# Bias of two expert stages: from matrix products to values that ScalarE and VectorE write into PSUM ahead of the products

## Chip, cores and metric

One core of one Trainium2 chip. The time is the device time of the whole program in microseconds; lower is better. Three runs of the kernel before gave 1727.47, 1729.02 and 1733.06 us (median 1729.02). One more execution was profiled.

## What is computed

The reference runs four layers on 8 x 256 tokens of width 256 (2048 rows). Each layer adds a cross-attention and then a feed-forward to the residual. The feed-forwards of layers 1 and 2 are mixtures of 8 experts, of which each token takes the 2 with the largest logits:

```python
def _L1_ffn_ref(x, Wr, W1, b1, W2, b2):          # layer 2: the same with 512 hidden columns
    logits = x_flat @ Wr
    w, ind = jax.lax.top_k(logits, K)            # K = 2 of E = 8
    w = jax.nn.softmax(w, axis=-1)
    ...
        h = jax.nn.gelu(x_flat @ W1e + b1e, approximate=False)
        y = h @ W2e + b2e
        return (acc + ce[:, None] * y, None)
```

Layer 1 has 1024 hidden columns, layer 2 has 512. Layers 0 and 3 have other feed-forwards and are touched by the change at two places only, named below.

## The kernel before

The kernel has one instruction stream per engine, written out by hand, and semaphores between them. Every engine takes its stream in order. PE is TensorE, DVE VectorE, ACT ScalarE, POOL GpSimd, and SP is the queue that issues most DMAs; POOL issues DMAs too.

**The expert stage** (`sparse` on PE, ACT and DVE, from line 989, 1384 and 1989; POOL from line 645; layers 1 and 2). A router and `plan` (line 1871) sort the 4096 pairs of token and expert by expert, each expert padded to tiles of 128 rows. There is room for `NT` = 39 tiles and all 39 are computed. With the given inputs the reference's router fills 36: experts 0 to 7 take 6, 6, 4, 5, 2, 6, 4, 3 tiles in layer 1 and 6, 4, 7, 4, 3, 4, 4, 4 in layer 2; the last three tiles hold no rows and are run with expert 7's weights. `plan` writes for every tile its expert (`table[0]`) and the offset of its weight slot (`table[1]`), for every expert the last of its tiles (`upto_e`), and the row numbers for the gathers (`idx`).

Each tile takes five steps. `a`: transpose the gathered rows (PE), copy as `xh` (ACT), take the rest as `xl` (DVE). `b`: products with W1 into PSUM, in halves of 512 columns, two in layer 1 and one in layer 2; then GELU (ACT). Each fp32 product is three products of high and low parts (lines 1026 to 1028, `xh`, `xl`, weights `whi`, `wlo`). `d`: transpose the GELU's result (PE, line 1037), copy as `hh` (ACT), the rest as `hl` (DVE). `e`: products with W2 into bank 5 (lines 1049 to 1051), copied out as `yo` (DVE, line 2023) and stored to `ys` in DRAM by SP.

The streams are staggered. In turn i PE does `d(i-1), b(i), a(i+1), e(i-1)`; ACT does `hh(i-1), GELU(i), xh(i+1)`; DVE does `hl(i-1)`, a cast, `xl(i+1)`, `yo(i-1)`.

**The biases before.** Line 1023 opens each half of `b` with a product of a 0/1 matrix `of_e` with the table `b1s`, and line 1046 opens `e` with `of_e` times `b2t`. `of_e` is written per tile by DVE's cast (line 2008), which reads a register from `table[0]` and waits for `split_done`, the semaphore that says that this expert's weights are split. `split_biases` (line 1978) makes `b1s` and `b2t` once per stage.

**The weights.** Experts use two slots in turn. POOL's `split(e)` (line 648) waits until all tiles of expert e-2 are done, writes `whi` (line 654), then `wlo` (line 656), then `reload(e)` issues the two loads of expert e+2. Between the splits POOL issues the gathers of later input tiles: 16 behind `split(2)`, 5 behind `split(3)`.

**Behind the stage** POOL waits until all 39 tiles are stored, then issues 64 gathers over both layers, 32 in each (line 691; eight in flight), and DVE adds them to the residual (line 2054).

**Layer 0.** DVE waits for `tri` and `iotas` (lines 427, 428 on SP; `later_in`) before it starts on the attention (line 1711).

Of the kernel before, what the change touches and what calls it, by code (L numbers as in the profile page):

```python
# [25 lines left out]
F32 = mybir.dt.float32  # L26
# [33 lines left out]
RING = 4096  # L60
W0 = KC * 9 * P + 9 * D
# [20 lines left out]
def _columns():  # L82
    at = 0
    for name, n in [("gate", 8), ("bq1", 2), ("bk1", 2), ("bq3", 2), ("bk3", 2), ("gamma_l", 2), ("gamma_h", 2),
                    ("b1_0", 9), ("norm_w", 2), ("conv_w", 24), ("conv_b", 8),
                    ("low16", 1), ("expert16", 1), ("part", 1)]:
        COLS[name] = (at, n)
        at += n
    return at
# [5 lines left out]
def build(nc, io, upto=8):  # L95

    ctx = ExitStack()
    with ctx:
# [38 lines left out]
        table = sb("table", [1, 2, NT], I32)  # L137
        upto_e = sb("upto_e", [1, 8], I32)
        is_e = sb("is_e", [P, NT], F32R)
# [66 lines left out]
        of_e = sb("of_e", [P, 4, P], F32R, fs)  # L206
# [6 lines left out]
        b1f = sb("b1f", [P, 8 * P], F32, fs)  # L213
        b1s = sb("b1s", [P, 8 * P], F32R, fs)
        b2g = sb("b2g", [P, D], F32, fs)
        b2t = sb("b2t", [P, D], F32R, fs)
# [23 lines left out]
        bh = hn[:].bitcast(F32R)  # L240
# [14 lines left out]
        def probs_at(t, h):  # L255

            return probs[:, 2 * (t % 2) + h, :] if t % 4 < 2 else probs2[:, 2 * (t % 2) + h, :]

# [44 lines left out]
        bias_v, split_hi, split_done, late_in = sem("bias_v"), sem("split_hi"), sem("split_done"), sem("late_in", 3)  # L303
# [37 lines left out]
        def rows_of(n, r, g):  # L341

            return parts[n][:, DH * r:DH * r + DH].rearrange("h d c t -> (d c) h t")[:, :, g * 512:(g + 1) * 512]

# [14 lines left out]
        def _(sp):  # L359
# [34 lines left out]
            for l in lo_l:  # L394
# [60 lines left out]
                if l in (1, 2):  # L455
                    sp.wait_ge(xo_done[l], B)
                    sp.dma_start(b1f[:, 0:NJ[l] * P], io[f"b1_{l}"]).then_inc(bias_in, 16)
                    sp.dma_start(b2g[:], io[f"b2_{l}"]).then_inc(bias_in, 16)
# [45 lines left out]
        def _(pool):  # L504
# [55 lines left out]
            for l in lo_l:  # L560
# [58 lines left out]
                if l == 0 and ffn(0):  # L619
# [15 lines left out]
                    pool.wait_ge(bias_in, 16)  # L635
# [9 lines left out]
                if l in (1, 2) and ffn(l):  # L645
                    n = 2 * KC * NJ[l] * P

                    def split(e):
# [37 lines left out]
                    pool.wait_ge(ys_out[0], 16 * ((NT + 1) // 2) * l)  # L686
                    pool.wait_ge(ys_out[1], 16 * (NT // 2) * l)
# [9 lines left out]
        def _(pe):  # L697
# [291 lines left out]
            def sparse(l):  # L989
# [26 lines left out]
                def b(i, q, off):  # L1016
                    p = q % 2
                    pe.wait_ge(xl_done, n0 + i + 1)
                    pe.wait_ge(e_done, n0 + i + 1)
                    for h in range(nh):  # L1020
                        if not (isinstance(i, int) and n0 + i == 0):
                            pe.wait_ge(gelu_done, h0 + nh * i - nh + h + 1 if not (isinstance(i, int) and i == 0) else h0)
                        pe.matmul(PS[:, 1 + h, :], of_e[:, q, :], b1s[:, h * 512:(h + 1) * 512], start=True, stop=False)  # L1023
                        for c in range(KC):
                            w = ds(off + (c * nj * P + h * 512), 512)
                            pe.matmul(PS[:, 1 + h, :], xh[:, p, c, :], hi[:, w], start=False, stop=False)  # L1026
                            pe.matmul(PS[:, 1 + h, :], xl[:, p, c, :], hi[:, w], start=False, stop=False)  # L1027
                            mm = pe.matmul(PS[:, 1 + h, :], xh[:, p, c, :], lo[:, w], start=False, stop=(c == KC - 1))  # L1028
# [12 lines left out]
                def e(i, q, off):  # L1041
                    pe.wait_ge(hl_done, h0 + nh * i + nh)
                    if not (isinstance(i, int) and n0 + i == 0):
                        pe.wait_ge(yo_done, n0 + i)
                    o = PS[:, 5, 0:D]
                    pe.matmul(o, of_e[:, q, :], b2t[:], start=True, stop=False)
                    for j in range(nj):
                        w = ds(off + (KC * nj * P + j * D), D)
                        pe.matmul(o, hh[:, j, :], hi[:, w], start=False, stop=False)  # L1049
                        pe.matmul(o, hl[:, j, :], hi[:, w], start=False, stop=False)  # L1050
                        mm = pe.matmul(o, hh[:, j, :], lo[:, w], start=False, stop=(j == nj - 1))  # L1051
# [12 lines left out]
                mm.then_inc(idx_mm, 1)  # L1064
                pe.wait_ge(hot_done, 2 * l)
# [4 lines left out]
                pe.wait_ge(bias_v, 4 * l)  # L1070
# [3 lines left out]
                a(1, 1, 1)  # L1074

# [145 lines left out]
        def _(act):  # L1221
# [162 lines left out]
            def sparse(l):  # L1384
# [15 lines left out]
                def b(i):  # L1400
                    for h in range(nh):
                        act.wait_ge(hid_mm, h0 + nh * i + h + 1)
                        nc.scalar.activation(hn[:, h * 512:(h + 1) * 512], PS[:, 1 + h, :], ACT.Gelu).then_inc(gelu_done, 1)  # L1403
# [7 lines left out]
                b(0)  # L1411
                a(1, 1)

                def turn(i):
                    d(i - 1)
                    if i < NT:
                        b(i)
# [4 lines left out]
                with act.Fori(0, (NT - 5) // 2) as k:  # L1422
                    for q in range(2):
                        i = 2 * k + q + 3
                        d(i - 1)
                        b(i)
# [89 lines left out]
        def _(dve):  # L1516
# [174 lines left out]
            def project(l):  # L1691

                if l == 0:
# [17 lines left out]
                    dve.wait_ge(later_in, 32)  # L1711
# [159 lines left out]
            def plan(l):  # L1871
# [18 lines left out]
                dve.wait_ge(pos_mm, l)  # L1890
# [80 lines left out]
                ts(upto_e[:], upto[0:1], 1.0 + (NT + 1) * (l - 1), None, ALU.add)  # L1971
                ts(is_e[:], of, col("expert16"), None, ALU.is_equal).then_inc(tables, 1)
# [4 lines left out]

            def split_biases(l):

                n = NJ[l] * P  # L1980
                dve.wait_ge(bias_in, 16 + 32 * l)
                for r, (v, h, o) in enumerate(((b1f[:, 0:n], bh[:, 0:n], b1s[:, 0:n]), (b2g[:], bh[:, 0:D], b2t[:]))):
                    nc.vector.tensor_copy(h, v).then_inc(bias_v, 1)
                    dve.wait_ge(bias_v, 4 * (l - 1) + 2 * r + 1)
                    nc.vector.scalar_tensor_tensor(o, h.bitcast(F32), col("low16"), v, ALU.mult, ALU.add
                                                   ).then_inc(bias_v, 1)
                    dve.wait_ge(bias_v, 4 * (l - 1) + 2 * r + 2)

            def sparse(l):
# [15 lines left out]
                def b(i, q):  # L2005
# [19 lines left out]
                b(0, 0)  # L2025
                a(0, 0)
                b(1, 1)
                a(1, 1)

                def turn(i):  # L2030
                    d(i - 1)
                    if i + 1 < NT:
                        b(i + 1, (i + 1) % 4)
                        a(i + 1, (i + 1) % 2)
                    e(i - 1, (i - 1) % 2, (i - 1) // 2 + 1)
                turn(1)
                turn(2)
                n = (NT - 4) // 4
                with dve.Fori(0, n) as k:
                    for q in range(4):  # L2040
                        i = 4 * k + q + 3
# [250 lines left out]
```

## Time and profile before

| | |
|---|---|
| runs | 1727.47, 1729.02, 1733.06 us; median 1729.02 |
| profiled execution, its own time | 1729.14 us |
| span, first to last instruction | 1727.3 us |
| TensorE's mean granted clock | 0.915 of full speed |
| busy: PE, DVE, ACT, POOL | 1389.8, 1089.7, 735.0, 640.4 us |
| busy share of the span | 80, 63, 43, 37% |

The busy shares are means over stages with different limits. The profile has a row per instruction with its start, its length and what ended the idle time before it; the rows used are in a section of their own.

### The profile page before, as it was taken

What the parts mean: (1) busy time and instruction counts of PE and PEld (TensorE: products, weight loads), DVE (VectorE), ACT (ScalarE), POOL (GpSimd) and SP (SyncE); (2) the same over time, 40 slices, a digit from 0 to 9 for tenths busy, and PEclk for the clock granted to TensorE, in tenths of its full rate; (3) what the DMA queues carried; (4) which work ended last, traced back from release to release, by engine and by line L of the source; (5) the groups of instructions that cost most, each with busy time, mean ns of one, the idle gap of its engine ahead of it and who ended that gap; (6) DMA issues with size and microseconds to landing.
All of it is one profiled execution on the core that took longest, in us unless ns stands there. A gap on an engine that the chain in (4) does not pass through costs nothing.

```text
span 1727.3 us, 29346 instructions
## 1 busy us (share of the span) xinstructions
PE 1389.8 (80%) x9799; PEld 998.5 (58%) x9800; DVE 1089.7 (63%) x2366; ACT 735.0 (43%) x1458; POOL 640.4 (37%) x681
## 2 busy tenths in 40 slices
PE   1499949997997499997998599937999766995876
PEld 1255528974665288887895255616878533554333
DVE  6266664345886725545536578685655566869787
ACT  2155545423885233332331178723344224872332
POOL 4463242012741127655305474104862544622000
PEclk9999979998999699998999779977999986998988
DMA  8996320059972212532014999122451596930001
GB/s 271 229 173 85 41 86 1 1 162 214 122 95 95 86 50 85 167 110 79 30 59 155 253 112 125 26 83 74 141 191 61 160 239 115 131 39 1 0 13 37
DMA packets 142797, 181.23 MB, mean 105 GB/s; under 512 B 21632, under 2 KB 110592, under 8 KB 142656
## 3 DMA queue, kind: packets, MB, share of 16 engines
q0 software_dynamic: 77472, 94.96, 32.6%
q1 hardware_dynamic: 65216, 84.81, 15.0%
q8 instruction: 69, 1.13, 0.3%
q14 instruction: 40, 0.33, 0.1%
HBM read 120.96 MB, written 50.07 MB: 99 GB/s over the span
## 4 chain that ended last, share of the span: by engine, by line
PE 57%; DVE 21%; DMA 8%; issue 5%; POOL 4%; ACT 3%; SPq 1%; DVEq 0%; POOLq 0%; ACTq 0%
PE PS L878 7%; PE PS L818 7%; PE PS L853 3%; DVE nm L1731 3%; PE PS L1051 3%; PE PS L1049 3%; PE PS L1050 3%; PE PS L1026 3%; PE PS L1027 3%; PE PS L1028 3%; PE PS L1037 2%; DMA stack<-mt 2%; PE PS L828 2%; DVE xng L1605 2%; PE PS L1023 2%
## 5 line engine op out<-in xcount | busy, mean ns | idle before, releaser
L1731 DVE TENSOR_REDUCE nm<-PS 128x2 f32<-128x512 f32 x512 | 336.6, 682 | 133.5 <-PE PS L818 56.1
L818 PE MATMUL PS<-stack 48*128 48x256 f32 x1024 | 141.9, 358 | 79.3 <-DVE nm L1731 38.8
L558 POOL DMA_DIRECT2D stack<-mt x128 | 71.3, 557 | 296.3 <-ACT mt L1317 294.0
L818 PEld LDWEIGHTS PS<-stack 48*128 48x128 f32 x1024 | 85.3, 206 | 165.5 <-DVE nm L1731 85.8
L1308 ACT ACTIVATE probs<-PS 128x512 f32<-128x512 f32 x256 | 138.9, 595 | 56.7 <-PE PS L861 31.7
L1308 ACT ACTIVATE xng<-PS 128x512 f32<-128x512 f32 x256 | 138.9, 595 | 48.7 <-PE PS L861 30.9
L1403 ACT ACTIVATE hn<-PS 128x512 f32<-128x512 f32 x117 | 70.0, 598 | 148.9 <-PE PS L1028 148.9
L1050 PE MATMUL PS<-whi,hl 128*128 x468 | 132.1, 282 | 0.0
L1049 PE MATMUL PS<-whi,hh 128*128 x468 | 132.1, 282 | 0.0
L1051 PE MATMUL PS<-wlo,hh 128*128 x468 | 132.0, 282 | 0.0
L1408 ACT ACTIVATE hh<-PS 128x512 fp32r<-128x512 f32 x117 | 65.8, 596 | 152.9 <-PE PS L1037 152.9
L853 PE MATMUL PS<-stack 49*128 49x256 f32 x1024 | 113.8, 300 | 5.0 <-DMA stack<-mt 2.0
L654 POOL TENSOR_TENSOR whi<-wslot,zero 128x4096 fp32r<-128x4096 f32 (+1 forms) x12 | 63.7, 5310 | 143.7 <-PE PS L1051 143.7
L2008 DVE CAST of_e<-is_e 128x128 fp32r (+1 forms) x78 | 90.4, 1159 | 26.8 <-POOL wlo L656 16.0
L691 POOL DMA_INDIRECT wslot<-ys_sorted,pos x64 | 61.6, 962 | 121.8 <-DMA ys_sorted<-yo 97.9
L2014 DVE TENSOR_TENSOR hl<-PS,hh 128x512 fp32r<-128x512 f32 x117 | 77.2, 687 | 41.7 <-ACT hh L1408 41.6
L1027 PE MATMUL PS<-whi,xl 128*128 x234 | 94.4, 403 | 0.0
L1026 PE MATMUL PS<-whi,xh 128*128 x234 | 94.2, 403 | 0.0
L1028 PE MATMUL PS<-wlo,xh 128*128 x234 | 94.0, 402 | 0.0
L853 PEld LDWEIGHTS PS<-stack 49*128 49x128 f32 x1024 | 84.6, 197 | 15.2 <-issue 10.2
L710 PE MATMUL PS<-ident,xng 128*128 128x128 f32 x192 | 33.5, 336 | 72.5 <-DVE xng L1605 58.9
L1049 PEld LDWEIGHTS PS<-whi,hh 128*128 128x128 f32 x468 | 89.3, 191 | 0.0
(293 smaller groups left out, 3401.5 us busy)
## 6 DMA issues: line engine op xcount, KB each, us to landing
stack<-qk_parts POOLq DMA_DIRECT2D x128, 256.0 KB, 4.2
qk_parts<-stack SPq DMA_DIRECT2D x32, 512.0 KB, 5.0
qk_parts<-q_parts SPq DMA_DIRECT2D x32, 512.0 KB, 7.6
stack<-qk_parts POOLq DMA_DIRECT2D x128, 128.0 KB, 3.8
wslot<-W_dram POOLq DMA_DIRECT2D x16, 1024.0 KB, 7.1
ys_sorted<-yo SPq DMA_DIRECT2D x78, 128.0 KB
wide<-ctxT_dram SPq DMA_DIRECT2D x16, 512.0 KB, 7.9
wslot<-W_dram POOLq DMA_DIRECT2D x16, 512.0 KB, 5.5
```

Source lines behind the costliest of these rows:

```text
L818: mm = pe.matmul(PS[:, (2 * t + h) % 3, qt * S:(qt + 1) * S], q[rows, qt * P:(qt + 1) * P], kk[rows], start=(l > 0 or qt == 0), stop=(l > ...
L853: mm = pe.matmul(PS[:, 3 + (2 * t + h) % 3, kt * S:(kt + 1) * S], kk[rows, kt * P:(kt + 1) * P], q[rows], start=(l > 0 or kt == 0), stop=( ...
L878: mm = pe.matmul(PS[32 * strip:32 * strip + 32, 6, 0:S], vpad[:, 2 * b + kt, (DH + 1) * head:(DH + 1) * head + 32], probs_at(t, h)[:, kt * ...
L1026: pe.matmul(PS[:, 1 + h, :], xh[:, p, c, :], hi[:, w], start=False, stop=False)
L1027: pe.matmul(PS[:, 1 + h, :], xl[:, p, c, :], hi[:, w], start=False, stop=False)
L1028: mm = pe.matmul(PS[:, 1 + h, :], xh[:, p, c, :], lo[:, w], start=False, stop=(c == KC - 1))
L1049: pe.matmul(o, hh[:, j, :], hi[:, w], start=False, stop=False)
L1050: pe.matmul(o, hl[:, j, :], hi[:, w], start=False, stop=False)
L1051: mm = pe.matmul(o, hh[:, j, :], lo[:, w], start=False, stop=(j == nj - 1))
L1308: nc.scalar.activation(probs_at(t, h), PS[:, 3 + (2 * t + h) % 3, :], ACT.Exp, scale=SCALE).then_inc(exp_done, 1)
L1731: nc.vector.tensor_reduce(nm[:, j % 2, at:at + 2], PS[:, (2 * t + h) % 3, :].rearrange("p (q n) -> p q n", q=2), AX.X, ALU.max, negate=Tru ...
L2008: nc.vector.tensor_copy(of_e[:, q, :], is_e[:, ds(i, 1)].bitcast(F32).broadcast_to([P, P])).then_inc(e_done, 1)
```

## The change

The bias products and `of_e`, `is_e`, `b1s`, `b2t`, `split_biases` go. Every expert's biases are loaded into SBUF as full tiles, the same row on all 128 partitions, in two slots (`bb`): 656 KB per expert in layer 1 (1280 columns), 393 KB in layer 2 (768 columns). ACT writes the first bias into PSUM ahead of `b` (`pre`, one instruction per half), into banks 1, 2 or 6, 7 for even and odd tiles; DVE writes the second into bank 5 ahead of `e`, behind `yo` of the tile before. The products then add to what is there. Five products at the head of the stage prepare the banks. The loads for experts 0 and 1 are issued on POOL ahead of the stage, those of experts 2 to 7 inside `split`, between `whi` and `wlo`, and `wlo` waits for them. ACT's `pre(i+1)` reads two registers from `table`, waits for `split_done` of its expert, and stands ahead of `GELU(i)`. POOL's gathers behind the stage wait for the last tile with rows instead of the 39th (`stored_e`, worked out by five small DVE instructions in `plan`). `ys` is filled once from `ctx` in layer 0, by a DMA ahead of `tri` and `iotas` on SP, and DVE waits for it as well.

```diff
@@ SP, layer 0
+                    sp.dma_start(ys[2 * T:], io["ctx"][0:NT * P - 2 * T, :]).then_inc(later_in, 16)
                     sp.dma_start(tri[:], io["tri"]).then_inc(later_in, 16)
                     sp.dma_start(iotas[:], io["iotas"]).then_inc(later_in, 16)
...
@@ DVE, layer 0
-                    dve.wait_ge(later_in, 32)
+                    dve.wait_ge(later_in, 48)
...
@@ POOL
+                    def load_biases(e):
+                        nc.gpsimd.dma_start(biases(l, e), io[f"b_{l}"][e * P:(e + 1) * P, :]).then_inc(bias_in, 16)
...
                         nc.gpsimd.tensor_tensor(wh, w, zero[:].broadcast_to([P, n]), ALU.add).then_inc(split_hi, 1)
+                        load_biases(e)
                         pool.wait_ge(split_hi, SPLITS * (l - 1) + 2 * CUTS + e - 1)
+                        pool.wait_ge(bias_in, 16 * (EXPERTS * (l - 1) + e + 1))
                         nc.gpsimd.tensor_tensor(wl, w, wh.bitcast(F32), ALU.subtract).then_inc(split_done, 1)
...
+                    pool.wait_ge(xo_done[l], B)
+                    for e in range(2):
+                        load_biases(e)
...
-                    pool.wait_ge(ys_out[0], 16 * ((NT + 1) // 2) * l)
-                    pool.wait_ge(ys_out[1], 16 * (NT // 2) * l)
+                    for p in range(2):
+                        pool.wait_ge(ys_out[p], pool.value_load(stored_e[0:1, p:p + 1], min_val=64, max_val=16 * (NT + 1)))
+                        nc.gpsimd.tensor_tensor(gone[:, p:p + 1], zero[:], zero[:], ALU.add)
...
@@ PE, b and e
-                    pe.wait_ge(e_done, n0 + i + 1)
                     for h in range(nh):
-                        if not (isinstance(i, int) and n0 + i == 0):
-                            pe.wait_ge(gelu_done, h0 + nh * i - nh + h + 1 if not (isinstance(i, int) and i == 0) else h0)
-                        pe.matmul(PS[:, 1 + h, :], of_e[:, q, :], b1s[:, h * 512:(h + 1) * 512], start=True, stop=False)
+                        pe.wait_ge(pre_done, h0 + nh * i + h + 1)
...
-                        pe.wait_ge(yo_done, n0 + i)
+                    pe.wait_ge(e_done, n0 + i + 1)
                     o = PS[:, 5, 0:D]
-                    pe.matmul(o, of_e[:, q, :], b2t[:], start=True, stop=False)
...
@@ PE, head of the stage
+                for bank in (1, 2, 5):
+                    pe.matmul(PS[:, bank, :], in_row[:, 0, :], in_row[:, 0:4, :].rearrange("p j n -> p (j n)"), start=True, stop=True)
...
                 b(0, 0, offs[0])
                 a(1, 1, 1)
+                pe.wait_ge(idx_done, 2 * l)
+                for bank in (6, 7):
+                    mm = pe.matmul(PS[:, bank, :], xh[:, 0, 0, :], hi[:, 0:512], start=True, stop=True)
+                mm.then_inc(pos_mm, 1)
...
@@ ACT
+                def pre(i, p):
+
+                    off = act.value_load(table[0:1, 2, ds(i, 1)], min_val=0, max_val=BIAS)
+                    act.wait_ge(split_done, act.value_load(table[0:1, 0, ds(i, 1)], min_val=1, max_val=2 * EXPERTS))
+                    for h in range(nh):
+                        if not (isinstance(i, int) and i < 2):
+                            act.wait_ge(gelu_done, h0 + nh * i - 2 * nh + h + 1)
+                        nc.scalar.activation(PS[:, hid_bank(p) + h, :], bb[:, ds(off + (D + h * 512), 512)], ACT.Identity).then_inc(pre_done, 1)
...
                         d(i - 1)
-                        b(i)
+                        pre(i + 1, q)
+                        b(i, 1 - q)
                         a(i + 1, q)
...
@@ DVE
-                    dve.wait_ge(split_done, dve.value_load(table[0:1, 0, ds(i, 1)], min_val=1, max_val=2 * EXPERTS))
-                    nc.vector.tensor_copy(of_e[:, q, :], is_e[:, ds(i, 1)].bitcast(F32).broadcast_to([P, P])).then_inc(e_done, 1)
+                    off = dve.value_load(table[0:1, 2, ds(i, 1)], min_val=0, max_val=BIAS)
+                    if not (isinstance(i, int) and n0 + i == 0):
+                        dve.wait_ge(yo_done, n0 + i)
+                    nc.vector.tensor_copy(PS[:, 5, 0:D], bb[:, ds(off, D)]).then_inc(e_done, 1)
...
                         d(i - 1)
-                        b(i + 1, q)
-                        a(i + 1, q % 2)
-                        e(i - 1, q % 2, 2 * k + q // 2 + 2)
+                        a(i + 1, q)
+                        e(i - 1, q, k + 2)
+                        pre(i)
```

## Rows read from the trace of the kernel before

**Rows 1.** Groups by line, ACT's GELU: count, busy us, mean ns, idle before it.

```profile
L1403 ACT ACTIVATE hn<-PS 128x512 f32<-128x512 f32 x117 | 70.0, 598 | 148.9 <-PE PS L1028 148.9
```

**Rows 2.** Timeline, PE, one turn in layer 1: start us, length us, engine, line.

```profile
641.53 0.39 PE L1023 MATMUL PS<-b1s,of_e 128*128 128x512 f32 x1
...
641.76 0.40 PE L1026 MATMUL PS<-whi,xh 128*128 x1
```

**Rows 3.** Timeline, DVE, the stage of layer 1.

```profile
624.62 0.42 DVE L2023 COPY yo<-PS 128x256 f32<-128x256 f32 x1 [1.81 <-PE PS L1051]
...
653.85 0.42 DVE L2023 COPY yo<-PS 128x256 f32<-128x256 f32 x1 [1.81 <-PE PS L1051]
...
663.52 6.58 DVE L2008 CAST of_e<-is_e 128x128 fp32r x1
...
677.46 0.42 DVE L2023 COPY yo<-PS 128x256 f32<-128x256 f32 x1 [1.91 <-PE PS L1051]
...
793.82 0.42 DVE L2023 COPY yo<-PS 128x256 f32<-128x256 f32 x1 [1.92 <-PE PS L1051]
...
911.84 0.42 DVE L2023 COPY yo<-PS 128x256 f32<-128x256 f32 x1 [3.34 <-PE PS L1051]
```

**Rows 4.** Timeline, POOL: two splits, and an attention step with a DMA issue.

```profile
768.22 7.01 POOL L654 TENSOR_TENSOR whi<-wslot,zero 128x4096 fp32r<-128x4096 f32 x1 [19.94 <-PE PS L1051]
775.31 8.81 POOL L656 TENSOR_TENSOR wlo<-wslot,whi 128x4096 fp32r<-128x4096 f32 x1
...
1013.08 1.29 POOL L552 TENSOR_TENSOR x_res<-x_res,bob 128x512 f32<-128x512 f32 x1
1014.32 0.57 POOL L531 DMA_DIRECT2D stack<-ones_rows_dram  x1
...
1305.05 3.60 POOL L654 TENSOR_TENSOR whi<-wslot,zero 128x2048 fp32r<-128x2048 f32 x1 [9.09 <-PE PS L1051]
1308.73 4.61 POOL L656 TENSOR_TENSOR wlo<-wslot,whi 128x2048 fp32r<-128x2048 f32 x1
```

**Rows 5.** Windows of 2 us in a stall: PE, PEld, DVE, ACT, POOL busy, clock, DMA, GB/s.

```profile
780.00:782.00 2.00, 0.00 (x0) 0.00 (x0) 0.00 (x0) 0.00 (x0) 2.00 (x1) 0.50 0.00 0
...
788.00:790.00 2.00, 2.00 (x7) 1.59 (x7) 0.00 (x0) 0.60 (x1) 0.00 (x0) 0.67 1.04 399
```

**Rows 6.** Timeline, the stage of layer 2, DVE and PE.

```profile
1190.39 0.42 DVE L2023 COPY yo<-PS 128x256 f32<-128x256 f32 x1 [0.24 <-PE PS L1051]
...
1236.13 0.69 DVE L2014 TENSOR_TENSOR hl<-PS,hh 128x512 fp32r<-128x512 f32 x1 [0.54 <-ACT hh L1408]
...
1237.00 0.23 DVE L2008 CAST of_e<-is_e 128x128 fp32r x1 [0.18 <-issue]
...
1237.25 0.28 PE L1049 MATMUL PS<-whi,hh 128*128 x1
...
1238.56 0.28 PE L1051 MATMUL PS<-wlo,hh 128*128 x1
...
1238.98 0.42 DVE L2023 COPY yo<-PS 128x256 f32<-128x256 f32 x1
...
1348.63 0.42 DVE L2023 COPY yo<-PS 128x256 f32<-128x256 f32 x1 [1.91 <-PE PS L1051]
```

**Rows 7.** POOL's transfers: line 516's landing, groups by line, page part 6.

```profile
DMA to landing us min/median/max: 4.1/5.5/8.6
...
L516 POOL DMA_DIRECT2D wslot<-W_dram x16 | 11.9, 743 | 62.3 <-DVE wlo L1799 53.8 <-DVE x_res L2054 6.9 <-POOL wlo L656 1.6
...
L664 POOL DMA_INDIRECT late<-x_tokens,idx x14 | 13.5, 966 | 4.0 <-issue 4.0
...
stack<-mt POOLq DMA_DIRECT2D x128, 4.0 KB, 2.5
```

**Rows 8.** The critical chain, layer 0 (start us, length us).

```profile
51.74 13.44 DMA iotas<-iotas_dram
```

**Rows 9.** Groups by line, DVE's sums behind the stages.

```profile
L2054 DVE SCALAR_TENSOR_TENSOR x_res<-wslot,gt,x_res 128x256 f32<-128x256 f32 x64 | 30.0, 479 | 7.3 <-DMA wslot<-ys_sorted,pos 3.9 <-DVE x_res L2054 0.5
```

More of the change, by code:

```diff
@@ L136, in build @@
         tile_e = sb("tile_e", [P, 3, NT])
-        table = sb("table", [1, 2, NT], I32)
+        table = sb("table", [1, 3, NT], I32)
         upto_e = sb("upto_e", [1, 8], I32)
-        is_e = sb("is_e", [P, NT], F32R)
+        gone = sb("gone", [P, 2])
+        filled = sb("filled", [1, 2], F32)
+        stored_e = sb("stored_e", [1, 2], I32)
         iotas = sb("iotas", [P, P])
@@ L1410, in sparse @@
                 a(0, 0)
-                b(0)
+                act.wait_ge(idx_mm, 2 * l)
+                act.wait_ge(tables, l)
+                act.wait_ge(bias_in, 16 * (EXPERTS * (l - 1) + 2))
+                pre(0, 0)
+                b(0, 0)
                 a(1, 1)
+                act.wait_ge(pos_mm, 2 * l)
+                pre(1, 1)
                 def turn(i):
                     d(i - 1)
+                    if i + 1 < NT:
+                        pre(i + 1, (i + 1) % 2)
                     if i < NT:
-                        b(i)
+                        b(i, i % 2)
                     if i + 1 < NT:
@@ L1970, in plan @@
                 ts(table[0:1, 1, :], odd[0:1], float(RING), None, ALU.mult)
-                ts(upto_e[:], upto[0:1], 1.0 + (NT + 1) * (l - 1), None, ALU.add)
-                ts(is_e[:], of, col("expert16"), None, ALU.is_equal).then_inc(tables, 1)
+                ts(table[0:1, 2, :], odd[0:1], float(BIAS), None, ALU.mult)
+                ts(upto_e[:], upto[0:1], 1.0 + (NT + 1) * (l - 1), None, ALU.add).then_inc(tables, 1)
+                then(ts(filled[:, 1:2], upto[0:1, 7:8], 0.5, -0.25, ALU.mult, ALU.add))
+                then(ts(filled[:, 1:2], filled[:, 1:2], MAGIC, -MAGIC, ALU.add, ALU.add))
+                then(tt(filled[:, 0:1], upto[0:1, 7:8], filled[:, 1:2], ALU.subtract))
+                for p, n in enumerate(((NT + 1) // 2, NT // 2)):
+                    ts(stored_e[:, p:p + 1], filled[:, p:p + 1], 16.0, 16.0 * n * (l - 1), ALU.mult, ALU.add)
                 dve.wait_ge(idx_mm, 2 * l)
@@ L2024, in sparse @@
                 dve.wait_ge(tables, l)
-                b(0, 0)
+                dve.wait_ge(bias_in, 16 * (EXPERTS * (l - 1) + 2))
                 a(0, 0)
-                b(1, 1)
+                pre(0)
                 a(1, 1)
@@ L2032, in turn @@
                     if i + 1 < NT:
-                        b(i + 1, (i + 1) % 4)
                         a(i + 1, (i + 1) % 2)
                     e(i - 1, (i - 1) % 2, (i - 1) // 2 + 1)
+                    if i < NT:
+                        pre(i)
                 turn(1)
                 turn(2)
-                n = (NT - 4) // 4
+                n = (NT - 4) // 2
                 with dve.Fori(0, n) as k:
-                    for q in range(4):
-                        i = 4 * k + q + 3
+                    for q in range(2):
+                        i = 2 * k + q + 3
                         d(i - 1)
-                        b(i + 1, q)
-                        a(i + 1, q % 2)
-                        e(i - 1, q % 2, 2 * k + q // 2 + 2)
-                for i in range(4 * n + 3, NT + 1):
+                        a(i + 1, q)
+                        e(i - 1, q, k + 2)
+                        pre(i)
+                for i in range(2 * n + 3, NT + 1):
                     turn(i)
@@ L2214, in _ @@
                 if l in (1, 2):
-                    split_biases(l)
                     route(l)
@@ L2248, in layout @@
         *[columns(a["L3_ffn_conv_w"][:, 0, tap]) for tap in range(3)], columns(a["L3_ffn_conv_b"]),
-        np.where(np.arange(P) // 8 == 1, -1.0, 0.0).astype(np.float32).reshape(P, 1),
-        (np.arange(P) % 8).astype(np.float32).reshape(P, 1),
         np.arange(P, dtype=np.float32).reshape(P, 1),
```

64 lines of the change are left out of this document (26 added, 38 removed).

## The prediction, made before the changed kernel was timed

> **What bounds the kernel now.** I read the page first: PE is the busiest engine at 80% of the span and also leads the chain of work that ended last. But the busy share is a mean over stages, so I went to the two expert stages, which the change rewrites. In the groups by line, ACT's GELU sat idle 148.9 us, all of it waiting for PE's products [rows 1]: in the stages ACT follows PE. Then the timeline. In layer 1 four undisturbed turns end 29.23 us apart, 7.31 us each, with PE's products back to back [rows 3]. Two things break that beat. First, while POOL splits weights, DVE's cast of `of_e` is held: one took 6.58 us, and the three turns around that split took 23.61 us, 1.68 us more than three beats [rows 3]. Second, a split can be late: expert 4 has two tiles, and from the start of the split for expert 5 to the end of those two tiles 25.60 us pass [rows 3, 4], 10.98 us more than two beats. Then the windows in that stall: PE's granted clock is down to 0.50 (1.2 GHz) by 780 us, and still at a mean of 0.67 in the window from 788 to 790, though PE had restarted soon behind the split's end at 784.1 us [rows 4, 5]. Some 4 us at half speed cost about 2 us. So the stages are bound by PE, broken by POOL.
>
> **What the change takes from PE.** From the start of a bias product of 512 columns to the next product 0.23 us pass [rows 2]. A turn in layer 1 loses two of these and one of 256 columns, at half of it: 0.58 us, so 6.73 us remain. Over 37 turns that is 21.5 us less. The cast goes too. In its place DVE writes a seed, the bias that goes into PSUM ahead of the products, from SBUF. Every timed DVE operation with an operand in PSUM that fell beside a split ran at its own length; so I take the seed as not held: five splits (the sixth is the late one) times 1.68 us, 8.4 us less.
>
> **What it adds to a split.** The bias load of experts 2 to 7 stands between `whi` and `wlo` on POOL, and `wlo` waits for it. Does POOL issue it while `whi` still runs? In the attention a DMA issue stands behind a tensor operation that takes 1.29 us from 1013.08, and it starts at 1014.32, where the operation ends [rows 4]. So the load begins behind `whi`. What it takes to land no row shows. The first weight load of a pair lands in 4.1 us at best, which is the smaller one, 512 KB; a transfer of 4 KB from POOL takes 2.5 us [rows 7]; bytes pass at 399 GB/s in a busy window [rows 5]. From 4.1 us, and with 0.1 us until POOL goes on, I take 3.9 us for 393 KB in layer 2 and 4.4 us for 656 KB in layer 1. Bounds: 3.5 and 4.1 us (2.5 us and the bytes), and 5.5 us, the median of rows 7. A split then takes 7.0 + 0.1 + 4.4 + 8.8 = 20.3 us in layer 1 and 3.6 + 0.1 + 3.9 + 4.6 = 12.2 us in layer 2.
>
> **Who waits.** ACT's `pre(i+1)` waits for the split and stands ahead of `GELU(i)`, so behind it hang GELU(i), `xh(i+1)`, DVE's `xl` and `yo`, and PE's `d(i)`. Before, only DVE's cast hung there and PE could still run `d(i)`. Behind the split's end come one or two seeds, a GELU (0.6 us each [rows 1]) and some 0.2 us: 2.0 us in layer 1, 1.4 us in layer 2. PE reaches `d` of the last tile of an expert with n tiles n-1 turns after the split starts. So the stall is split + 2.0 (or 1.4) - (n-1) turns. The split starts when the expert two before is done and POOL is free: behind `split(2)` lie 16 gathers at 0.97 + 0.28 = 1.25 us and two issues of 0.74 us, 21.5 us; behind `split(3)` five gathers, 7.8 us [rows 7].
>
> Layer 1, from the end of expert 0, turns of 6.73 us. `split(2)` is covered by six tiles. `split(3)` starts at 20.3 + 21.5 = 41.8, so PE may go on at 64.1 and would be there at 60.6: 3.5 us. `split(4)`, over five tiles, and `split(6)`, over six, are covered. `split(5)` over two tiles: 22.3 - 6.7 = 15.6 us. `split(7)` over four: 2.1 us. Together 21.2 us, plus 2 us of clock for each of the two longer ones, 25.2 us, against 10.98 us before: 14.2 us more. Layer 1 in all: -21.5 - 8.4 + 14.2 = **-15.7 us**.
>
> Layer 2: from the first to the last output 158.24 us pass before, over 38 turns [rows 6]. The new turn is not PE's: a register read and a wait put 0.87 us between the starts of `hl` and the cast [rows 6], and the seed has the same read. From the last product of `e` to `yo` 0.42 us, read 0.87, seed 0.42 (as `yo`), `hl` 0.69, back to PE 0.14 (as the other way, 0.42 less the product's 0.28), the run of `e` 1.31 us [rows 6]: 3.85 us. ACT's two reads per turn make a second chain of that length; I take 3.95 us. Bounds: 3.5 (PE's own) and 4.3 us (a read unhidden). 38 turns: 150.1 us. The stalls by the same rule (13.6 us from a split's start to PE): `split(2)` over four tiles 1.8; `split(3)`, which starts at 33.7 behind the gathers, over seven tiles 6.0; `split(4)`, from 53.7, over four 4.2; `split(5)` over three 5.7; `split(6)` and `split(7)` 1.7 each: 21.1 us, and 2 us of clock for the three longer ones. 150.1 + 21.1 + 6.0 = 177.2, so **+19.0 us**. With the bounds of the turn alone +13 to +25.
>
> **Other edits.** At the head of each stage the first tile's products wait for two register reads and a seed, the second's for the prepared banks as well: 1.7 + 0.6 us less the cast and its read, 1.1 us, and some 0.8 us for the second; 2 us per stage, **+4.0** (bounds 0 and 8). `split_biases` on DVE costs nothing today, as DVE then waits for PE's router. In layer 0 DVE waits for `iotas`, which is on the chain until 65.2 us [rows 8]. The fill of `ys`, 0.92 MB, is issued ahead of it on SP: 2.3 us at 399 GB/s [rows 5], **+2.3** (bounds 0 and 13.4, a transfer there [rows 8]). The earlier gathers: three empty tiles, over 10 us, are ample to issue the first eight, but DVE waits only 3.9 us for gathers over both layers [rows 9], since the next layer's keys stand ahead of its sums: **-3.9**. The first two bias loads of a stage hide behind the router and the plan; POOL's new wait for the attention's end is behind it too.
>
> **Sum:** -15.7 + 19.0 + 4.0 + 2.3 - 3.9 = +5.7 us on the profiled execution's 1729.14 us (span 1727.3): 1734.8, say **1735 us**. That execution lies 0.1 us from the median of the runs.
>
> **Rivals.** *Small prices (faster or the same).* Loads land at the lower bounds and the register reads hide, so layer 2 turns in 3.5 us: layer 1 -16.7, layer 2 +9.4, sum -4.9: **1724**. Against it: the 0.87 us of rows 6. The Trainium skill (DMA: Bandwidth & Descriptors, Anatomy of one DMA) gives 2.0 us plus the bytes at 436 GB/s for a POOL-issued load, by which I estimate 2.9 and 3.5 us; with them in place of my landings the sum would be about 1726. The 4.1 us of rows 7 for 512 KB are longer than the 3.2 us of that fit, so I stay with the rows.
>
> *The load is hidden (faster).* If POOL's queue issues it at the start of `whi`, `whi` covers it. Then only expert 4's short run stalls PE in layer 1 (17.9 - 6.7 + 2), -27.7 us, and layer 2 stalls 2.9 us, -5.2 us: -30.5 with the rest, **1699**. The place is POOL between lines 654 and 656. It decides from a landing 0.6 us shorter per split on, where the sum changes sign (about 10 us of the sum hang on each us). Against it: rows 4.
>
> *The seed is held as the cast was (slower).* Then the 8.4 us stay, and in layer 2 about 8 us (158.24/38 = 4.16 against 3.95 a turn): **1751**. For it: the seed reads SBUF, as the cast did, and no row shows a DVE operation from SBUF to PSUM. Against it, the Trainium skill (SBUF — State Buffer, Who interferes with whom) says that only an operation in a two-port mode or with two SBUF inputs shares POOL's port; the trace's copies out of PSUM agree with it, at 0.42 us [rows 3].
>
> *The gathers come no earlier.* If `stored_e` lets POOL go only at the last store, 3.9 us stay: **1739**.
>
> **Chances.** Forecast 0.41, small prices 0.23, hidden load 0.15, held seed 0.14, gathers 0.07. About 0.3%, 5.2 us, is what a measurement can tell from no change. The forecast's own spread, 1728 to 1744, gives 0.25 slower and 0.16 the same; small prices 0.10 faster and 0.13 the same; hidden load all faster; held seed all slower; gathers 0.06 slower, 0.01 the same. Faster 0.25, same 0.30, slower 0.45. The range, 1712 to 1756, takes in the held seed and a landing at 5.5 us (some 14 us more), and leaves out the hidden load.
>
> **What would show it.** Right: no bias products, turns of 6.7 us in layer 1; a gap of 4 to 4.5 us between `whi` and `wlo` in every split; ACT's seed waiting for `wlo`, with PE idle 4 us and more at two or three changes of expert in layer 2; the first gathers three tiles before the stage's end. Wrong: bias transfers that overlap `whi`; layer 2 without new stalls; seeds of several us beside a split; DVE starting layer 0 at 65 us as before.

## The result, and the profile after

Ten runs of the changed kernel gave a median of 1739.64 us (1735.99 to 1745.86), ten of the kernel before 1728.67 us. The ratio is 1.0063, 95% interval [1.0048, 1.0079]: the change costs 11 us, and 5.7 were forecast. The profiled execution took 1739.11 us (span 1737.2 us, clock 0.914), 9.97 us more than that of before. The outputs `yo` cut the two executions into the same five stretches:

| stretch | before, us | after, us | difference |
|---|---|---|---|
| start to the first `yo` of layer 1 | 617.32 | 624.46 | +7.14 |
| stage of layer 1, first to last `yo` | 294.52 | 284.02 | -10.50 |
| to the first `yo` of layer 2 | 278.55 | 277.31 | -1.24 |
| stage of layer 2, first to last `yo` | 158.24 | 175.89 | +17.65 |
| to the end of the device time | 380.51 | 377.43 | -3.08 |

The rows of these cuts, DVE's timeline of the kernel after (they answer to [rows 3] and [rows 6]):

```profile
624.46 0.42 DVE L2053 COPY yo<-PS 128x256 f32<-128x256 f32 x1 [1.69 <-PE PS L1057]
631.19 0.42 DVE L2053 COPY yo<-PS 128x256 f32<-128x256 f32 x1 [1.69 <-PE PS L1057]
...
658.13 0.42 DVE L2053 COPY yo<-PS 128x256 f32<-128x256 f32 x1 [1.52 <-PE PS L1057]
...
908.48 0.42 DVE L2053 COPY yo<-PS 128x256 f32<-128x256 f32 x1 [3.31 <-PE PS L1057]
...
1185.79 0.42 DVE L2053 COPY yo<-PS 128x256 f32<-128x256 f32 x1 [0.64 <-PE PS L1057]
...
1361.68 0.42 DVE L2053 COPY yo<-PS 128x256 f32<-128x256 f32 x1 [1.86 <-PE PS L1057]
```

From the second row to the third four turns pass: 26.94 us, 6.73 each, where it was 7.31. So PE got its 0.58 us a turn, and 37 turns give 21 us. Layer 1 still gained only 10.5 us, so much was given back inside the stage. The groups by line say to whom:

```profile
L1423 ACT ACTIVATE PS<-bb 128x512 f32 x117 | 67.2, 596 | 108.2 <-issue 54.9 <-POOL wlo L666 53.2
...
L1049 PE MATMUL PS<-ident,hn 128*128 128x128 f32 x468 | 67.0, 281 | 35.2 <-ACT hn L1428 31.8 <-issue 3.2
...
L666 POOL TENSOR_TENSOR wlo<-wslot,whi 128x4096 fp32r<-128x4096 f32 (+1 forms) x12 | 81.2, 6769 | 47.7 <-DMA bb<-b_dram 47.7
```

Read them from the bottom. POOL's `wlo` stood idle 47.7 us in twelve splits, all of it for the bias load: 4.0 us each. ACT's first bias write (L1423) waited 53.2 us for `wlo`. PE's transposes of the GELU's result, the step `d`, waited 31.8 us for ACT, in a place where it had waited 0.3 us before the change:

```profile
L1037 PE MATMUL PS<-ident,hn 128*128 128x128 f32 x468 | 64.9, 275 | 2.4 <-issue 1.9 <-ACT hn L1403 0.3
```

POOL's timeline shows one split of each layer:

```profile
765.88 7.00 POOL L662 TENSOR_TENSOR whi<-wslot,zero 128x4096 fp32r<-128x4096 f32 x1 [10.10 <-PE PS L1057]
772.85 0.57 POOL L654 DMA_DIRECT2D bb<-b_dram  x1
777.15 8.80 POOL L666 TENSOR_TENSOR wlo<-wslot,whi 128x4096 fp32r<-128x4096 f32 x1 [3.73 <-DMA bb<-b_dram]
...
1256.93 0.78 POOL L521 DMA_DIRECT2D wslot<-W_dram  x1
1257.67 0.85 POOL L524 DMA_DIRECT2D wslot<-W_dram  x1
1258.49 3.66 POOL L662 TENSOR_TENSOR whi<-wslot,zero 128x2048 fp32r<-128x2048 f32 x1
1262.03 0.61 POOL L654 DMA_DIRECT2D bb<-b_dram  x1
1268.03 4.59 POOL L666 TENSOR_TENSOR wlo<-wslot,whi 128x2048 fp32r<-128x2048 f32 x1 [5.38 <-DMA bb<-b_dram]
```

The load is issued when `whi` ends, in every split, as forecast from [rows 4]. From the end of `whi` to the start of `wlo` the six splits of layer 1 lost 4.3 to 5.6 us (mean 5.0), those of layer 2 3.3 to 5.9 us (mean 4.0). The first split shown is the one for expert 5. PE's and ACT's timelines behind it:

```profile
786.16 1.12 ACT L1423 ACTIVATE PS<-bb 128x512 f32 x2 [18.82 <-POOL wlo L666]
...
787.21 1.06 ACT L1428 ACTIVATE hn<-PS 128x512 f32<-128x512 f32 x2
787.92 1.97 PE L1049 MATMUL PS<-ident,hn 128*128 128x128 f32 x8 [15.42 <-ACT hn L1428]
```

ACT waits for `wlo` to end at 785.95 us, writes two biases, runs two GELUs, and PE goes on 2.0 us behind the split's end after 15.42 us of nothing. The windows there give the clock (us; busy us of PE, PEld, DVE, ACT, POOL; granted clock; DMA share; GB/s):

```profile
776.00:778.00 2.00, 0.00 (x0) 0.00 (x0) 0.00 (x0) 0.00 (x0) 0.85 (x1) 0.50 0.10 38
...
788.00:790.00 2.00, 2.00 (x9) 2.00 (x10) 1.28 (x5) 1.22 (x4) 0.01 (x1) 0.50 0.89 317
790.00:792.00 2.00, 2.00 (x6) 1.52 (x6) 1.25 (x2) 1.16 (x3) 0.00 (x0) 0.50 1.03 352
792.00:794.00 2.00, 2.00 (x11) 1.61 (x10) 0.00 (x0) 1.22 (x3) 0.00 (x0) 0.91 0.98 357
```

PE restarts at 0.50 (1.2 GHz) and is busy at that level for some 4 us, much as [rows 5] showed of the stall before.

Two smaller parts. DVE starts layer 0 3.2 us later than in [rows 8], behind `iotas`:

```profile
68.60 0.69 DVE L1765 TENSOR_REDUCE nm<-PS 128x2 f32<-128x512 f32 x1 [28.12 <-DMA iotas<-iotas_dram]
```

And DVE's sums behind the stages no longer wait for gathers (groups by line; it answers to [rows 9], where 3.9 us were left):

```profile
L2085 DVE SCALAR_TENSOR_TENSOR x_res<-wslot,gt,x_res 128x256 f32<-128x256 f32 x64 | 30.0, 479 | 3.4
```

### The profile page after: what moved, and what is told of

It is laid out like the page before. It is cut to its first block, busy times and chain, and to the rows that moved or that the text cites. A ratio compares the mean times of both kernels' runs of the same rounds, so it can differ in the third digit from the quotient of the medians.

```text
span 1737.2 us, 30003 instructions
## 1 busy us (share of the span) xinstructions
PE 1369.6 (79%) x9614; PEld 971.9 (56%) x9615; DVE 1027.7 (59%) x2368; ACT 793.9 (46%) x1576; POOL 649.5 (37%) x701
## 4 chain that ended last, share of the span: by engine, by line
PE 48%; DVE 21%; POOL 11%; DMA 9%; issue 5%; ACT 4%; SPq 1%; ACTq 0%; DVEq 0%; POOLq 0%
PE PS L892 6%; PE PS L1037 6%; PE PS L1057 6%; PE PS L832 6%; POOL wlo L666 4%; PE PS L867 3%; POOL whi L662 3%; DMA stack<-mt 3%; DVE nm L1765 3%; DMA bb<-b_dram 2%; PE PS L842 2%; DVE xng L1639 2%; DVE x_res L2085 2%; DVE amx L2189 2%; PE PS L1049 2%
## 5 line engine op out<-in xcount | busy, mean ns | idle before, releaser
L1057 PE MATMUL PS<-whi,hh 128*128 x468 | 139.7, 299 | 5.3 <-DVE hl L2044 4.9
L1423 ACT ACTIVATE PS<-bb 128x512 f32 x117 | 67.2, 596 | 108.2 <-issue 54.9
L1037 PE MATMUL PS<-whi,xh 128*128 x234 | 103.4, 442 | 15.9 <-ACT PS L1423 8.1
L666 POOL TENSOR_TENSOR wlo<-wslot,whi 128x4096 fp32r<-128x4096 f32 (+1 forms) x12 | 81.2, 6769 | 47.7 <-DMA bb<-b_dram 47.7
L1057 PEld LDWEIGHTS PS<-whi,hh 128*128 128x128 f32 x468 | 90.1, 193 | 10.5 <-issue 10.2
L1049 PE MATMUL PS<-ident,hn 128*128 128x128 f32 x468 | 67.0, 281 | 35.2 <-ACT hn L1428 31.8
L867 PEld LDWEIGHTS PS<-stack 49*128 49x128 f32 x1024 | 84.0, 195 | 16.8 <-issue 10.5
L2028 DVE TENSOR_TENSOR xl<-PS,xh 128x128 fp32r<-128x128 f32 x78 | 19.1, 286 | 120.5 <-ACT xh L1408 120.5
```

Source lines behind the costliest of these rows:

```text
L867: mm = pe.matmul(PS[:, 3 + (2 * t + h) % 3, kt * S:(kt + 1) * S], kk[rows, kt * P:(kt + 1) * P], q[rows], start=(l > 0 or kt == 0), stop=( ...
L1037: add = lambda x, w: pe.matmul(PS[:, hid_bank(p) + h, :], x[:, p, c, :], w, start=False, stop=True, skip_group_check=True)
L1049: mm = pe.transpose(PS[:, 3 + h, t * P:(t + 1) * P], hn[:, (4 * h + t) * P:(4 * h + t + 1) * P], ident[:])
L1057: add = lambda x, w: pe.matmul(o, x, w, start=False, stop=True, skip_group_check=True)
L1423: nc.scalar.activation(PS[:, hid_bank(p) + h, :], bb[:, ds(off + (D + h * 512), 512)], ACT.Identity).then_inc(pre_done, 1)
```

## Experiments

The theory: the changed kernel loses because every split is longer by the landing of a bias load, and because ACT waits for the split ahead of a GELU that PE needs. The rivals: the seeds themselves, the register reads, the fill or the gathers. Each kernel below is the changed one with one edit, unless it says more; ratios are to the kernel before, on the same chip.

### The bias load ahead of `whi`

```diff
                         pool.wait_ge(tiles_done, ...)
+                        nc.gpsimd.tensor_tensor(gone[:, 0:1], zero[:], zero[:], ALU.add)
+                        load_biases(e)
                         pool.wait_ge(w_in[slot], ...)
                         nc.gpsimd.tensor_tensor(wh, ...)
-                        load_biases(e)
```

(The small operation only carries the wait of `tiles_done`.)

> The bias load of experts 2 to 7 is issued on POOL ahead of whi instead of between whi and wlo. Theory (the load between whi and wlo makes every split late): the gap between whi and wlo falls from 5.0 us (layer 1) and 4.0 us (layer 2) to 0.1 us, and the issue costs 0.6 us ahead of whi, so a split is 4.4 and 3.3 us shorter. In layer 1 the stall at split(3), 6.6 us, goes, those at split(5) and split(7) shrink by 4.4 us each: about -15 us. In layer 2 all stalls but the one at split(5) go: about -19 us. The time is 1705 us, 1698 to 1712. Rival A (the order on ACT and DVE costs, not the load): stays above 1730 us. Rival B (the load is still late behind a whi of 3.6 us in layer 2): layer 1 as said, layer 2 -12 us or less, 1713 us.

Measured: 1719.18 us, ratio 0.9941 [0.9920, 0.9961], 20 us less than the changed kernel and faster than the one before. The stage of layer 1 took 268.74 us, 15.3 us less, as expected: the stall at `split(3)` is gone, and the one gap left in layer 1, 1.84 us at `split(4)`, is covered by the tiles of expert 3. Layer 2 lost only 5.3 us, not 19, so the time is above the expected range. POOL's timeline there:

```profile
1236.11 0.78 POOL L521 DMA_DIRECT2D wslot<-W_dram  x1
1236.86 0.83 POOL L524 DMA_DIRECT2D wslot<-W_dram  x1
...
1237.81 0.60 POOL L654 DMA_DIRECT2D bb<-b_dram  x1
1238.40 3.63 POOL L664 TENSOR_TENSOR whi<-wslot,zero 128x2048 fp32r<-128x2048 f32 x1
1248.69 4.57 POOL L667 TENSOR_TENSOR wlo<-wslot,whi 128x2048 fp32r<-128x2048 f32 x1 [6.66 <-DMA bb<-b_dram]
```

In `split(4)` the load took 10.7 us to land, and `wlo` waited 6.66 us; in `split(3)` it waited 2.40 us. In the four other splits of layer 2 the gap is 0.1 us. Both late ones follow right behind a `reload`, whose two loads of 512 KB were issued 1 to 2 us before. (Sizes in the trace are in units of 1024 bytes; this bias load, 384 KB, is the prediction's 393 KB.) So the price of the load is shown, and a second cause stands behind it in layer 2.

### The bias load ahead of the weights too

```diff
+                        load_biases(e)
+                        if e in (3, 4):
+                            reload(e - 1)
...
                         if e < 4:
                             gather_late(e - 1)
-                        reload(e)
+                        if e not in (2, 3):
+                            reload(e)
```

> As the kernel with the load ahead of whi, and for experts 4 and 5 of the reload (issued in the splits for experts 3 and 4) the order is turned: the bias load of the coming split first, the 1 MB of weights behind it. Theory: the gaps left in layer 2 there, 2.4 us at split(3) and 6.7 us at split(4), are bias loads that stand in POOL's DMA queue behind weights issued a microsecond before; they fall to 0.1 us, and layer 2 loses about 9 us: 1710 us, 1705 to 1715. Rival (the two gaps come from something else, such as the gathers' own transfers): gaps stay, 1719 us. A second rival: weights issued later land late for the next split, which waits for them: a new gap ahead of whi of split(5), 1719 us or more.

Measured: 1709.94 us, ratio 0.9889 [0.9867, 0.9911]; layer 2 took 163.33 us, 7.2 us less than in the kernel above. POOL's timeline, the same two splits:

```profile
1216.27 0.60 POOL L654 DMA_DIRECT2D bb<-b_dram  x1
1216.86 0.76 POOL L521 DMA_DIRECT2D wslot<-W_dram  x1
...
1222.10 4.62 POOL L669 TENSOR_TENSOR wlo<-wslot,whi 128x2048 fp32r<-128x2048 f32 x1
...
1240.41 4.54 POOL L669 TENSOR_TENSOR wlo<-wslot,whi 128x2048 fp32r<-128x2048 f32 x1 [0.94 <-DMA bb<-b_dram]
```

The waits fell from 2.40 to nothing and from 6.66 to 0.94 us, and the next split did not wait for its weights. So the order on the queue bears on how late the bias load is. It is not the whole cause: in the last experiment below the order is the same, and the load of `split(4)` still takes 10.0 us to land.

### Two loads in each split

```diff
                         load_biases(e)
+                        pool.wait_ge(bias_in, ...)
+                        load_biases(e)
```

> Inside each split the bias load is made twice, one after the other, with a wait behind each. Theory: each split is longer by another 5.0 us in layer 1 and 4.0 us in layer 2; layer 1 +20 us (split(3) takes two of them, split(5) and split(7) one each), layer 2 +28 us (seven of them). The time is 1787 us, 1775 to 1800. Rival (splits are mostly covered, what costs is the length of the turns): +15 us or less, 1755 us at most.

Measured: 1793.56 us (two runs), ratio 1.0376 [1.0329, 1.0423], 54 us over the changed kernel. The price doubled, and the stages took 22.8 and 29.7 us more (306.84 and 205.60 us). PE's wait in `d` rose with it (groups by line):

```profile
L1051 PE MATMUL PS<-ident,hn 128*128 128x128 f32 x468 | 69.6, 288 | 77.0 <-ACT hn L1430 74.0 <-issue 3.0
```

From 31.8 to 74.0 us. Together with the first experiment this is a dose and its response in both directions: the length of a split reaches the end, as the prediction's rule says.

### ACT's `pre` behind GELU and `xh`

```diff
                         d(i - 1)
-                        pre(i + 1, q)
                         b(i, 1 - q)
                         a(i + 1, q)
+                        pre(i + 1, q)
```

> ACT's bias write for tile i+1 (pre) stands behind GELU(i) and xh(i+1) instead of ahead of them; nothing else changes. Theory (what hangs behind pre costs about 2 us at each late split in layer 1 and 1.2 us in layer 2, and the split's own length the rest): -6 us in three stalls of layer 1, -7 us in six of layer 2, so 1727 us, 1722 to 1733. Rival A (the order on ACT is the main cost, the split's length is not): layer 1 loses all 29 us of its stalls and the time falls to 1700 us or less. Rival B (the write now comes late in every turn, as its two register reads of 0.85 us stand behind xh): the turn of layer 2 grows by 0.2 us or more and the time stays at 1739 us or rises.

Measured: 1730.49 us, ratio 1.0010 [0.9994, 1.0027], 9 us less than the changed kernel; the stages of layers 1 and 2 took 7.7 and 3.4 us less. The order on ACT costs less than the load (9 us against 20), as the theory has it. The part in layer 2 is half of what was expected, but one execution's stage of layer 2 is known to some 3 us only: the last two single edits below leave its code as it is in the changed kernel and took 178.6 us there, where the changed kernel took 175.89. What the timeline shows is that PE now waits about 0.3 us for `pre` in about half of the turns, so something of the order's gain is paid back.

### DVE's register read ahead of `yo`

```diff
+                        off = offset(i)
                         e(i - 1, q, k + 2)
-                        pre(i)
+                        pre(i, off)
```

> DVE reads the register for the second bias ahead of the copy yo instead of behind it; nothing else changes. Theory (the undisturbed turn of layer 2, 3.97 us, is the chain yo, read, bias write, hl, first product of e): the time between yo and the bias write falls by 0.4 us or so, and the turn to 3.6 us. Turns in which PE waits for a split gain nothing, about 18 of 38 count: -6 us, 1733 us, 1729 to 1736. Rival A (the two reads on ACT set the turn): turn and time unchanged, 1739 us. Rival B (the read takes its time ahead of yo instead, so yo is late): turn unchanged or longer.

Measured: 1739.01 us, ratio 1.0054 [1.0039, 1.0070]: nothing gained, and the stage of layer 2 took 176.05 us as against 175.89. DVE's timeline, first a turn of the changed kernel, then one of this kernel:

```profile
1338.34 0.42 DVE L2053 COPY yo<-PS 128x256 f32<-128x256 f32 x1
1339.24 0.43 DVE L2038 COPY PS<-bb 128x256 f32 x1 [0.48 <-DVE yo L2053]
```

```profile
1340.63 0.61 DVE L2030 SCALAR_TENSOR_TENSOR xl<-PS,cols,xh 128x128 fp32r<-128x128 f32 x2 [1.56 <-ACT xh L1412]
1341.59 0.42 DVE L2055 COPY yo<-PS 128x256 f32<-128x256 f32 x1 [0.35 <-issue]
1342.14 0.43 DVE L2040 COPY PS<-bb 128x256 f32 x1
```

The seed follows `yo` by 0.55 us, where it was 0.9 to 1.0 us in an undisturbed turn, but `yo` itself now stands 0.2 to 0.35 us behind `xl` in most turns, with no other engine to wait for ("issue"): the read is paid there. And the two reads on ACT, 0.8 us between `hh` and `pre`, were still in the turn. The rows fit both rivals, and the theory that DVE's read behind `yo` alone sets the turn fell.

### All reads in idle time

The kernel with `pre` behind, and besides:

```diff
                         d(i - 1)
+                        regs = reads(i + 1)
                         b(i, 1 - q)
                         a(i + 1, q)
-                        pre(i + 1, q)
+                        pre(i + 1, q, *regs)
...
                         d(i - 1)
+                        off = offset(i)
                         a(i + 1, q)
                         e(i - 1, q, k + 2)
-                        pre(i)
+                        pre(i, off)
```

> ACT's pre behind GELU and xh, as before, and now also its two register reads moved to where ACT waits for PE anyway (ahead of GELU), and DVE's read to where DVE waits for ACT (ahead of xl). Theory: with the reads in idle time nothing but PE's own work sets the undisturbed turn of layer 2; it falls from 3.97 us to 3.6 us, about 18 of 38 turns count, so 7 us less than the 1730.5 us of the kernel with pre behind: 1724 us, 1719 to 1728. Rival (the chain through the engines is as long without the reads, by hand-over times): turn 3.9 us or more, 1730 us.

Measured: 1724.83 us, ratio 0.9976 [0.9964, 0.9988], 5.7 us less than with `pre` behind alone. First the outputs of three undisturbed turns in layer 2 in the changed kernel, then of the same three turns in this one (DVE's timelines), then this kernel's group of ACT's bias writes:

```profile
1334.15 0.42 DVE L2053 COPY yo<-PS 128x256 f32<-128x256 f32 x1
...
1338.34 0.42 DVE L2053 COPY yo<-PS 128x256 f32<-128x256 f32 x1
...
1346.57 0.42 DVE L2053 COPY yo<-PS 128x256 f32<-128x256 f32 x1
```

```profile
1323.58 0.42 DVE L2060 COPY yo<-PS 128x256 f32<-128x256 f32 x1
...
1327.30 0.42 DVE L2060 COPY yo<-PS 128x256 f32<-128x256 f32 x1
...
1335.28 0.42 DVE L2060 COPY yo<-PS 128x256 f32<-128x256 f32 x1
```

```profile
L1426 ACT ACTIVATE PS<-bb 128x512 f32 x117 | 67.6, 606 | 46.4 <-POOL wlo L666 41.8 <-issue 4.5
```

The three turns take 12.42 us in the changed kernel, 4.14 each, and 11.70 us here, 3.90 each. Over all 38 turns of the stage the median falls from 4.00 to 3.78 us (with `pre` behind alone it is 4.13). ACT's idle time ahead of the bias writes that was its own ("issue") fell from 54.9 to 4.5 us. So the reads were in the turn, at some 0.2 us of it. Which engine's reads count for how much is not shown: ACT's were not moved alone, and DVE's stands ahead of `xl` here, not ahead of `yo` as in the experiment before.

### The fill of `ys` later

```diff
-                    sp.dma_start(ys[2 * T:], ...).then_inc(later_in, 16)
                     sp.dma_start(tri[:], io["tri"]).then_inc(later_in, 16)
...
                     sp.dma_start(b2b[:], io["b2_0"]).then_inc(later_in, 16)
+                    sp.dma_start(ys[2 * T:], ...).then_inc(later_in, 16)
...
-                    dve.wait_ge(later_in, 48)
+                    dve.wait_ge(later_in, 32)
```

> The fill of ys is issued behind the attention of layer 0, behind b2b, and DVE no longer waits for it at the start of layer 0. Theory: DVE starts layer 0 at 65.4 us instead of 68.6, and 3.2 us less is left at the end: 1736.4 us, 1734 to 1738. If the 2.5 us that a later load of mt in layer 0 lost came from the fill too, 1734 us. Rival (something else sets the start, or the time is taken back later): 1739 us.

Measured: 1734.14 us, ratio 1.0045 [1.0026, 1.0064]; by the two ratios the fill costs 0.18%, 3.1 us, with intervals that overlap. DVE starts layer 0 at 65.38 us, as before the change. The extra 2.5 us in layer 0 cannot be put down to the fill: the other kernels here that keep it have their first `yo` at 619.6 to 624.2 us, and the two without it at 617.75 and 621.86 us, so the spread of executions is larger than that.

### Gathers that wait for all 39 stores

```diff
-                    for p in range(2):
-                        pool.wait_ge(ys_out[p], pool.value_load(stored_e[0:1, p:p + 1], ...))
-                        nc.gpsimd.tensor_tensor(gone[:, p:p + 1], zero[:], zero[:], ALU.add)
+                    pool.wait_ge(ys_out[0], 16 * ((NT + 1) // 2) * l)
+                    pool.wait_ge(ys_out[1], 16 * (NT // 2) * l)
```

> POOL's gathers behind the stage wait for all 39 stores again, as before the change; the five small DVE instructions stay. Theory: DVE's sums wait 3.9 us for gathers again, and about 3 us of it reach the end: 1743 us, 1741 to 1745. Rival (the earlier gathers are worth nothing): 1739.6 us.

Measured: 1745.23 us, ratio 1.0093 [1.0073, 1.0113], 5.2 us over the changed kernel by the two ratios, whose intervals just overlap. DVE's wait for gathers is back (groups by line):

```profile
L2084 DVE SCALAR_TENSOR_TENSOR x_res<-wslot,gt,x_res 128x256 f32<-128x256 f32 x64 | 30.0, 479 | 7.3 <-DMA wslot<-ys_sorted,pos 4.2
```

So this part of the change gains: 4.2 us of wait by the trace, 5.2 us by the ratios.

### The edits that gained, together

The loads ahead of `whi` and of the weights, `pre` behind, the reads in idle time, the fill later.

> The four edits that gave time, together: the bias load ahead of whi and ahead of the weights of the reload, ACT's pre behind GELU and xh, the reads of ACT and DVE in idle time, the fill of ys behind the attention of layer 0. Theory: from the 1710 us with the loads first, 3 us less for the fill, 2 us less at the one late split left in layer 1, and in layer 2 a turn 0.25 us shorter in some 30 turns that no split covers, 7 us less, of which a split that is late again takes some back: 1699 us, 1693 to 1704, faster than the kernel before by 1.5% or more. Rival (the gains overlap: shorter turns only wait longer for the splits): 1707 us.

Measured: 1699.55 us (1696.85 to 1702.52), ratio 0.9832 [0.9816, 0.9849]: 28 us faster than the kernel before. The stages took 267.38 us and 155.88 us, both less than before the change (294.52 and 158.24). One gap is left (groups by line):

```profile
L669 POOL TENSOR_TENSOR wlo<-wslot,whi 128x4096 fp32r<-128x4096 f32 (+1 forms) x12 | 81.6, 6799 | 5.2 <-DMA bb<-b_dram 4.3
```

It is `split(4)` of layer 2 again, 4.33 us, though the bias load now precedes the weights: it took 10.0 us to land, where the longest with that order had taken 6.5 us in the kernel with the loads first. The transfers' share of that stretch is at 1.0 in the windows, with SP's loads and stores of tiles in flight; which of them holds it was not tried.

## Why the prediction was right, and where its terms were off

The forecast was slower by 5.7 us against the profiled execution, 1735 us; measured were 1739.64 us, slower, and inside 1712 to 1756. The mechanism was right: a split lengthened by the load, with ACT's bias write between it and PE. That the sum came within 5 us is in part luck, as its terms err both ways. By its own terms, us:

| term | forecast | shown |
|---|---|---|
| bias products of layer 1 | -21.5 | -21 (37 turns of 6.73) |
| casts held by POOL | -8.4 | gone |
| late splits of layer 1 | +14.2 | +18.4 |
| layer 1 in all | -15.7 | -10.5 |
| layer 2 | +19.0 | +17.7 |
| heads of the stages | +4.0 | +2.4 |
| fill of `ys` | +2.3 | +3.1 |
| gathers | -3.9 | -5.2 |

The terms shown for the two layers, the heads, the fill and the gathers add to 7.5 us, of the 9.97 us between the two profiled executions; the rest is the 2.5 us in layer 0, which lie within the spread of executions.

**The split.** "The load begins behind `whi`" held in all twelve. The gap, forecast at 4.5 and 4.0 us with the 0.1 us until POOL goes on, came to 5.0 and 4.0 us. The Trainium skill (DMA: Bandwidth & Descriptors, Anatomy of one DMA) would give 3.5 and 2.9 us for these sizes, an estimate from its fit. The trace's shortest of sixteen bias loads took 3.2 us and the median 4.1 us, so the bounds from rows were the better guide.

**The late splits of layer 1 are the term that was mis-sized.** Two turns around `split(3)`, `split(5)` and `split(7)` took 20.08, 31.14 and 18.52 us, where two undisturbed ones take 13.46: stalls of 6.6, 17.7 and 5.1 us, 29.4 together. The prediction had 21.2 and 4 of clock, 25.2. The rule was right (the split, 2.0 us more, less n-1 turns); its landing was 0.5 us short, `split(3)` pays twice for that, and PE's restart at the low clock was counted at two stalls where the windows show it at all three (mean granted clock 0.92 and 0.91 in the two turns around `split(3)` and `split(7)`, 0.73 in those around `split(5)`). Four landings of 0.5 us and the third restart of 2 us are 4.0 of the 4.2 us.

**The seed is not held.** The row of DVE's seed, all 78 of them (min/median/max ns):

```profile
L2038 DVE COPY PS<-bb x78: 427/428/429, 609.3 to 1358.8; 128x256 f32 x78
```

Beside a split or not, it takes 428 ns, where the cast took up to 6.58 us [rows 3]. That ends the rival at 1751 us. The rule that the prediction set against it (the Trainium skill, SBUF — State Buffer, Who interferes with whom) agrees with this row.

**Layer 2** came out near its forecast, by parts that err both ways. The 29 turns without a stall take 4.03 us on average, where 3.95 were forecast: 3 us more over 38 turns. The other nine turns hold stalls of 23 us, against 27 forecast with the clock: `split(5)` costs 7.7 us, as forecast, `split(3)` 5.4 and not 8.0. In the two turns around `split(4)`, 4.7 us where 6.2 were forecast, the longer one, 7.92 us, waits for no split at all but for an input tile that SP loads:

```profile
1268.04 0.44 PE L1027 MATMUL PS<-ident,xg 128*128 128x128 f32 x2 [2.59 <-DMA xg<-xng]
```

From 1264 to 1268 us the transfers' share is above 1.0 in the windows, with the reloaded weights, the bias load and SP's loads in flight. The bias load of `split(4)` falls into the same stretch, which has the longest gap of all, 5.9 us. The prediction took one landing for every split of a layer and saw neither wait; which transfer holds up which is not shown. That the turn has a chain through register reads was right: between the starts of `yo` and the seed lie 0.9 to 1.0 us, where 0.87 were forecast, and with ACT's reads and DVE's moved the median turn fell to 3.78 us.

**Small terms.** From the last write of `upto_e` to the first `yo` the two heads grew by 1.4 and 1.1 us, not 2 each. The first gathers start at 892.26 us, ahead of the empty tiles' end, so the rival in which they come no earlier is out, and going back to the old wait costs 5.2 us, a little more than the 3.9 us that DVE had waited.

**The hidden load** (1699 us) was refused because of [rows 4], rightly. Moved by hand, the same load gave 1719 and, with the queue's order mended, 1710 us. The rival's time took the load to be free in layer 2 too, and left out the other transfers that hold it up there.

## To carry to other kernels

Moving work off the busiest engine is worth only what the stage's pace lets through: here 21 us of PE's products went, and a load put between two dependent steps of another engine took back more. A transfer that something must wait for is issued ahead of the work that can cover it, and ahead of larger transfers on the same queue that nobody needs yet; where all the transfers together keep the DMA engines at a share of 1.0, as here in layer 2, that order alone was not enough. In a short turn, put a register read where its engine waits anyway: moved to a place where it stands in front of work, DVE's read gained nothing.

## What the runs showed that was not expected

- A bias load of 384 KB issued about 1 us behind two weight loads of 512 KB from the same engine took 10.7 us to land, where the median was 4.8 us in that kernel. With the order turned the longest took 6.5 us in one kernel and 10.0 us in another, so the order is not all of it.
- Two register reads and their wait cost ACT 0.8 us a turn when they stood in front of work, and next to nothing (54.9 us of its own idle time down to 4.5 us in 117 writes) when they stood ahead of a wait for PE.
- A turn of PE lost 2.6 us to the load of an input tile while weights, a bias load and SP's loads kept the DMA engines at a share of 1.0; before the change the four waits of that kind in layer 2 were 0.25 to 0.75 us each.
